# Start-up loads issued earlier and ScalarE's work re-ordered inside a state-space and attention kernel

## The chip, the cores and the metric

The kernel runs on one core of one Trainium2 chip, in one launch. Each core has a matrix engine (PE, with its weight loads as PEld), a vector engine (DVE), a scalar engine (ACT), a general engine (POOL), and a queue engine (SP) that issues transfers. The metric is the device time of one execution in microseconds (us); lower is better. Every time below is in us unless it is marked ns.

## The reference, cut to what matters

The input is 8 batches of 512 tokens with 256 features, all float32. The whole is four residual blocks. The first is a Mamba block, the only one that the change touches together with the gate block behind it:

```python
h = layernorm(x); xz = rmsnorm(h) @ in_proj_w; xi, z = split(xz)
xc = silu(conv1d(xi, 4 taps));  dbc = xc @ x_proj_w
delta = softplus(dbc[:64] @ dt_proj_w + dt_b);  B, C = dbc[64:80], dbc[80:96]
s[t] = exp(delta[t] * A) * s[t-1] + delta[t] * xc[t] * B[t]      # 16 states per feature
y = (sum_n s[t] * C[t] + D * xc) * silu(z);  x1 = ... + y @ out_proj_w
x1 = x1 + relu(layernorm(x1) @ ffn_w1 + b1) @ ffn_w2 + b2
```

```python
for t in range(8):      # a gated recurrence over the batches, on layernorm(x)
    f = sigmoid(x[t] @ wf.T + c @ uf.T + bf); i = sigmoid(x[t] @ wi.T + c @ ui.T + bi)
    c = f * c + i * tanh(x[t] @ wc.T + c @ uc.T + bc)
out = tanh(x @ wo.T + c @ uo.T + bo)
```

An attention block and a second gate block follow.

## The kernel before

Every engine runs one program, in order, and the programs meet in semaphores. A function written with `e.wait_ge` stops its whole engine until the count is there.

**First phase (0 to about 750 us).** A loop `for i in range(NB + 2)` on every engine is a hand-made pipeline over the 8 batches. In iteration i the scan of batch i runs (`s`), the input side of batch i+1 (`mid`), the layer norms of batch i+2 (`front`), the output side and feed-forward layer of batch i-1 (`back`), and the gate of batch i-2 (`gate`). So iterations 2 to 6 hold all five parts or all but `front`; iterations 0 and 1 lack `back` or `gate`, iteration 7 lacks `mid`, and 8 and 9 have no scan. An iteration has 16 steps u, one for each unit of the scan. For unit u, POOL makes `bx` (L1003), ACT makes `decay` (two exponentials, L792), DVE runs two scans (L566) and multiplies by C (L569, the semaphore `hc_dve`). `decay` has two buffers in PSUM, so `decay(n)` waits until DVE is through with unit n-2 (L785 to L789). On ACT, `decay(i, u + 1)` stands ahead of the other work of step u (L883 to L941), and that other work is what the change re-orders.

**The ring of three banks.** All other products of PE go to three PSUM banks in turn. `first_uses` (L60) writes their order out: in iteration 3 it is ..., `gi` x2, `bturn` x2, `xp`, `ffn` x4, `dt` x2, `ffn4` x4, `gc` x2, ... `ring_free` (L341) makes PE wait, ahead of use k, until use k-3 has been emptied by ACT or DVE. So the fourth product `ffn(3)` waits for the emptying of `ffn(0)`, and `ffn4(1)` for that of `dt(0)`. `ffn` and `ffn4` are emptied by `back_relu` (L816), `dt` by `mid_delta` (a softplus, L779), `gi` by `gate_i` (L834), `bturn` by `back_turned` (L808). PE's order (L1200 to L1253) is not changed: ..., `z`, `gi`, `bturn`, `xp`, `sums(0)`, `ffn` 0 to 3, `dt`, `ffn4` 0 to 3, `sums(1)`, ... The `bturn` transposes wait for `back_apply` (L796).

**Table loads.** Exponential, softplus and SiLU need different tables of ACT, and an ACT_TABLE_LOAD stands ahead of each change: one ahead of `silu_z`, one ahead of the next `decay`, one ahead of `mid_delta`, one ahead of the `decay` behind it.

**The start.** SP issues every transfer, in one order, and waits in it. Nothing of the first scan can begin until `ddb[0]` and `bcb[0]` are in: these are broadcast loads (512 KB each into SBUF) of `dd` and `bc`, which the kernel itself writes to DRAM first. `first_bx` (L538) on DVE, at the head of the scan, waits for both. `w_small`, `w_mamba`, `w_ffn`, `w_state` and `w_gate` count the weights in. At the end of `first_batches`, `more_weights` loads w1, w2 (1024 KB each), wx (768 KB) and wo (256 KB); uh (768 KB) and uo (256 KB) are loaded ahead of the `bc` store, and DVE halves them (L645, L646) just ahead of `first_bx`.

**Second phase.** Attention and the second gate block, from about 760 us to the end; it shares no line with the change.

Of the kernel before, what the change touches and what calls it, by code (L numbers as in the profile page):

```python
# [177 lines left out]
def build(nc, t_in, out):  # L178
    ctx = ExitStack()
    with ctx:  # L180
        sem = lambda name: ctx.enter_context(nc.semaphore(name))
# [3 lines left out]
        kn = lambda ap: ap.rearrange("(k p) n -> p k n", p=P)  # L185
# [27 lines left out]
        wx, uh = sb("wx", NF, 3 * D), sb("uh", NF, 3 * D)  # L213
# [74 lines left out]
        second.close()  # L288


        w_small, w_mamba, w_ffn, w_state, w_gate, w_att = (sem(f"w_{n}") for n in ("small", "mamba", "ffn", "state", "gate", "att"))
        dve_own, act_own, pool_own = sem("dve_own"), sem("act_own"), sem("pool_own")
        set_bias, set_A, exp_A, set_pool, c_init = (sem(n) for n in ("set_bias", "set_A", "exp_A", "set_pool", "c_init"))
        x_in, xh_sent = [sem(f"x_in{i}") for i in range(2)], [sem(f"xh_sent{i}") for i in range(4)]
# [67 lines left out]
        def sp_first(e):  # L362
# [12 lines left out]
            def more_weights():  # L375
                e.dma_start(w1, kn(t_in["w1"])).then_inc(w_ffn, 16)
                e.dma_start(w2, kn(t_in["w2"])).then_inc(w_ffn, 16)
                e.dma_start(wx, kn(t_in["wx"])).then_inc(w_gate, 16)
                e.dma_start(wo, kn(t_in["wo"])).then_inc(w_gate, 16)

            def bc_load(b, q):
                e.wait_ge(bc_sent[b % 2], 16 * (b // 2 + 1))
                if b > 0:
                    hc_done(e, b - 1, 2 + q)
                src = bc_dram[b % 2].rearrange("(c s q g) t -> s q c (g t)", c=2, s=SG, q=2)
                for c in range(2):
                    e.dma_start(bcb[q][:, c].rearrange("p g t -> p (g t)"),
                                src[:, q, c].unsqueeze(0).to_broadcast([EB, SG, 2 * L])).then_inc(bc_in[q], 16)
# [15 lines left out]
            def first_batches():  # L404

                e.wait_ge(xh_ok, 1)
                e.dma_start(rows_of(xh_dram[0]), x_front).then_inc(xh_sent[0], 16)
                e.dma_start(uh, kn(t_in["uh"])).then_inc(w_state, 16)
                e.dma_start(uo, kn(t_in["uo"])).then_inc(w_state, 16)
                ring_out(e, "xp", 0, 0)  # L410
                e.dma_start(bc_dram[0], dbc[RANK:NR, :]).then_inc(bc_sent[0], 16)
                dd_first = dd_dram[0].rearrange("(f p) c t -> p f c t", p=P)
                e.wait_ge(du_half, 1)
                e.dma_start(dd_first[:, 0], dd_out[:, 0]).then_inc(dd_half, 16)
                e.wait_ge(du_ok, 1)
                e.dma_start(dd_first[:, 1], dd_out[:, 1]).then_inc(dd_sent, 16)
                bc_load(0, 0)
                for j in range(4):
                    dd_load(0, j)
                bc_load(0, 1)  # L420
                e.wait_ge(xh_sent[0], 16)
                e.dma_start(x_front, x_tile(2)).then_inc(x_in[0], 16)
                e.wait_ge(xh_ok, 2)
                e.dma_start(rows_of(xh_dram[1]), x_back).then_inc(xh_sent[1], 16)
                more_weights()

            first_batches()
            for i in range(NB + 2):
# [58 lines left out]
        def dve_first(e, own):  # L487
# [153 lines left out]
            for f in range(NF):  # L641
                first_delta(f)
            first_sum(1)
            e.wait_ge(w_state, 32)
            e.tensor_scalar(uh, uh, 0.5, None, ALU.mult).then_inc(set_gate, 1)  # L645
            e.tensor_scalar(uo, uo, 0.5, None, ALU.mult).then_inc(set_gate, 1)  # L646
            first_bx()
# [27 lines left out]
        def act_first(e, own):  # L675
# [83 lines left out]
            def silu_x(b):  # L759
                e.wait_ge(conv_ok, 2 * b + 2)  # L760
                if b >= 2:
                    ring_done(e, "out", b - 2, 1)
                    e.wait_ge(du_ok, b - 1)
                e.activation(xc[b % 2], feat(mid0), ACT.Silu).then_inc(xc_ok, 1)
# [67 lines left out]
            def gate_i(b, f):  # L832
                ring_done(e, "gi", b, f)
                e.activation(feat(X1)[:, f, :], ring("gi", b, f), ACT.Tanh, bias=half_bias[:, 2 + f:3 + f], scale=0.5).then_inc(r_act, 1)  # L834
# [44 lines left out]
            for i in range(NB + 2):  # L879
# [3 lines left out]
                for u in range(NUNIT):  # L883
# [10 lines left out]
                    if u == 3 and mid:  # L894
                        silu_z(i + 1)
                        silu_x(i + 1)
                    if u == 3 and back:
                        back_apply(i - 1)
                    if u == 3 and gate:
                        gate_i(i - 2, 0)  # L900
                        gate_i(i - 2, 1)
                    if u == 4 and back:
                        back_turned(i - 1)
                    if u == 6 and mid:
                        mid_dbc(i + 1)
                    if u == 6 and back:
                        back_relu(i - 1, 0)
                        back_relu(i - 1, 1)
                    if u == 7 and back:
                        back_relu(i - 1, 2)  # L910
                        back_relu(i - 1, 3)
                    if u == 7 and mid:
                        for f in range(NF):
                            mid_delta(i + 1, f)
                    if u == 8 and back:
# [137 lines left out]
        def pe_first(e):  # L1053
# [102 lines left out]

            def gate_xwo(b):
                if b == 0:
                    e.wait_ge(w_gate, 32)
                ring_out(e, "gturn", b, 1)  # L1160
                for u in range(2):
                    ring_free(e, "xwo", b, u)
                    token_product(ring("xwo", b, u), u, feat(X0), wo).then_inc(r_pe, 1)
# [1101 lines left out]
```

## Time and profile before

| what | us |
|---|---|
| three runs | 1525.04, 1521.68, 1523.19 |
| median | 1523.19 |
| time of the profiled run | 1525.04 |
| its span in the profile | 1523.3 |
| busy in the span: PE, DVE, ACT, POOL | 1365.3, 1129.6, 857.9, 646.1 |

The span is what the trace covers; the run's own time is 1.7 us longer. Busy shares are means over stages with different limits, so what an edit is worth is read in the stage where it stands. In the rows, L and a number is a line of the kernel, `x4` the number of instructions merged into one row, and a bracket at the end says how long the engine had been idle and who ended that.

### The profile page before, as it was taken

The page shows a single profiled execution, that of the slowest core. Times are in us where ns is not written, and L with a number is a line of the kernel's source. Part 1 is how long each engine was busy: PE and PEld are TensorE (multiplying, and loading weights), DVE is VectorE, ACT ScalarE, POOL GpSimd, SP SyncE. Part 2 cuts the span into 40 slices and gives each one's busy share as a digit, 9 for nine tenths or more (in the row PEclk, how much of TensorE's full clock was granted, in tenths as well). Part 3 has the DMA queues.
Part 4 walks back from the last instruction along what each step waited for, and adds up shares of the span by engine and source line. Part 5 has one row for each costly group of instructions (what it writes and reads, how often), then busy time and mean ns, then how long its engine had stood idle before and what let it go on. Part 6 is the DMA issues. An engine that isn't in the chain of part 4 may idle for free.

```text
span 1523.3 us, 17326 instructions
## 1 busy us (share of the span) xinstructions
PE 1365.3 (90%) x5574; PEld 664.6 (44%) x5574; DVE 1129.6 (74%) x1814; ACT 857.9 (56%) x1488; POOL 646.1 (42%) x387
## 2 busy tenths in 40 slices
PE   6427799999999998999858889999999999999998
PEld 2103445454545555555422334444445454444444
DVE  4889888989899898931278877786868777776335
ACT  6656676767676764531104656556565656555633
POOL 2596969797969685723033212213130222100000
PEclk9757999999999999999957999999999999999999
DMA  4843443434343433012073333343232433330145
GB/s 139 285 143 112 127 151 130 139 134 138 137 137 96 160 139 112 28 42 69 25 168 85 91 79 78 78 98 85 59 96 59 98 72 68 72 71 3 35 143 170
DMA packets 93802, 158.04 MB, mean 104 GB/s; under 512 B 8608, under 2 KB 74720, under 8 KB 90592
## 3 DMA queue, kind: packets, MB, share of 16 engines
q1 hardware_dynamic: 93712, 156.94, 35.7%
q8 instruction: 45, 0.74, 0.2%
q14 instruction: 45, 0.37, 0.1%
HBM read 110.91 MB, written 46.01 MB: 103 GB/s over the span
## 4 chain that ended last, share of the span: by engine, by line
PE 61%; DVE 15%; issue 10%; POOL 6%; ACT 5%; DMA 2%; SPq 0%; POOLq 0%; ACTq 0%; DVEq 0%
PE psum L1070 23%; PE psum L2055 8%; PE psum L1989 7%; PE psum L1963 6%; PE psum L1978 5%; DVE mx L1452 5%; PE psum L1933 4%; DVE psum L566 3%; PE psum L1122 2%; POOL hb L1003 2%; PE psum L1095 1%; DVE middle L549 1%; DVE stats L1428 1%; ACT back L796 1%; PE psum L2150 1%
## 5 line engine op out<-in xcount | busy, mean ns | idle before, releaser
L1703 ACT ACTIVATE pw<-psum 128x512 f32<-128x512 f32 x512 | 302.1, 598 | 274.3 <-PE psum L1978 270.9
L1452 DVE TENSOR_REDUCE mx<-psum 128x1 f32<-128x512 f32 x512 | 344.0, 686 | 151.7 <-PE psum L1963 150.5
L1003 POOL TENSOR_TENSOR hb<-ddb,bcb 128x1024 f32<-128x1024 f32 x127 | 296.6, 2359 | 69.0 <-DVE middle L549 54.5
L566 DVE TENSOR_TENSOR_SCAN psum<-psum,hb 128x512 f32<-128x512 f32 x224 | 261.6, 1213 | 22.9 <-POOL hb L1003 12.2
L1963 PE MATMUL psum<-kp,qp 96*128 96x512 bf16 x512 | 203.6, 403 | 33.0 <-DVE mx L1452 21.6
L792 ACT ACTIVATE psum<-ddb,A_neg 128x512 f32<-128x512 f32 x256 | 165.4, 682 | 84.0 <-DVE hb L569 67.1
L1978 PE MATMUL psum<-qp,kp 99*128 99x512 bf16 x512 | 197.6, 387 | 5.0 <-ACT pw L1703 4.3
L1871 POOL TENSOR_TENSOR rstd<-rstd,neg_half 128x4 f32<-128x4 f32 x16 | 16.3, 1017 | 415.2 <-DVE rstd L1437 415.2
L569 DVE TENSOR_TENSOR hb<-psum,bcb 128x1024 f32<-128x1024 f32 x112 | 137.2, 1225 | 3.9
L1989 PE MATMUL psum<-pw,v_sb 128*32 128x512 f32 x1024 | 124.3, 602 | 0.5 <-ACT pw L1703 0.5
L1070 PE MATMUL psum<-back,w 128*128 128x512 f32 x256 | 114.9, 600 | 4.0 <-ACT back L808 1.9
L1963 PEld LDWEIGHTS psum<-kp,qp 96*128 96x128 bf16 x512 | 50.5, 99 | 144.8 <-DVE mx L1452 65.3
L1978 PEld LDWEIGHTS psum<-qp,kp 99*128 99x128 bf16 x512 | 49.5, 97 | 124.0 <-issue 91.2
L1122 PE MATMUL psum<-hb,sel 128*32 128x512 f32 x512 | 68.8, 659 | 23.5 <-DVE xc L578 11.9
L1070 PE MATMUL psum<-w,gate 128*128 128x256 f32 x384 | 88.1, 379 | 0.0
L1070 PE MATMUL psum<-late,wx 128*128 128x512 f32 x184 | 87.1, 596 | 0.0
L1070 PE MATMUL psum<-c_state,uh 128*128 128x512 f32 x184 | 86.5, 592 | 0.0
L2055 PE MATMUL psum<-second,wx 128*128 128x512 f32 x168 | 86.0, 592 | 0.0
L2055 PE MATMUL psum<-c_state,uh 128*128 128x512 f32 x168 | 85.8, 591 | 0.0
L1070 PEld LDWEIGHTS psum<-back,w 128*128 128x128 f32 x256 | 47.0, 190 | 71.4 <-issue 54.4
L1070 PEld LDWEIGHTS psum<-w,gate 128*128 128x128 f32 x384 | 73.0, 190 | 9.9
L1895 POOL TENSOR_TENSOR attend<-attend,parts_sb 128x1024 f32<-128x1024 f32 x14 | 32.8, 2346 | 87.8 <-ACT parts_sb L1745 87.6
(214 smaller groups left out, 2085.2 us busy)
## 6 DMA issues: line engine op xcount, KB each, us to landing
ddb<-dd SPq DMA_DIRECT2D x64, 512.0 KB, 6.8
bcb<-bc SPq DMA_DIRECT2D x32, 512.0 KB, 6.7
parts<-parts_sb SPq DMA_DIRECT2D x96, 128.0 KB
qp<-parts SPq DMA_DIRECT2D x32, 256.0 KB, 7.8
dd<-dd_out SPq DMA_DIRECT2D x7, 1024.0 KB, 4.9
kp<-parts SPq DMA_DIRECT2D x16, 384.0 KB, 4.7
x_back<-x_dram SPq DMA_DIRECT2D x9, 512.0 KB, 8.4
xh_back<-xh SPq DMA_DIRECT2D x8, 512.0 KB, 3.8
```

The costliest lines, as they stand in the source:

```text
L566: e.tensor_tensor_scan(to[:, g, :], a[:, g, :], h[:, g, :], 0.0, ALU.mult, ALU.add).then_inc(scan_ok, 1)
L569: e.tensor_tensor(h, a, bcb[q][:, 1, :, :], ALU.mult).then_inc(hc_dve, 1)
L792: e.activation(dA[n % 2][:, g, :], ddb[k % NSLOT][:, 0, :], ACT.Exp, scale=A_neg[:, a:a + 1]).then_inc(dA_ok, 1)
L1003: e.tensor_tensor(hb[n % NHB], ddb[k % NSLOT][:, 1:2, :].to_broadcast([P, 2, L]), bcb[q][:, 0, :, :], ALU.mult).then_inc(bx_ok, 2 if n == ...
L1070: ins = e.matmul(to, l, r, start=k == 0, stop=k == len(terms) - 1)
L1122: ins = e.matmul(bank(4)[jj * EB:(jj + 1) * EB, :], sel, h[:, g, :], start=(q == 0 and g == 0), stop=(q == 1 and g == 1))
L1452: used.up(e.tensor_reduce(mx[u % 2][:, n:n + 1], score_bank(used.n), AXIS.X, ALU.max))
L1703: e.activation(pw[n % NPW], bank(5 + n % 2), ACT.Exp, scale=HD ** -0.5).then_inc(exp_ok, 1)
L1963: used.up(e.matmul(score_bank(used.n), qp[u % 3][0:NROW, h, t * P:(t + 1) * P], kp[u % 3][0:NROW, h, :], start=True, stop=True))
L1978: e.matmul(bank(5 + n % 2), kp[u % 3][0:NROW + 3, h, kt * P:(kt + 1) * P], qp[u % 3][0:NROW + 3, h, :], start=True, stop=True).then_inc(st ...
L1989: ins = e.matmul(bank(7)[hh * VW:(hh + 1) * VW, :], v_sb[b % 2][:, kt, f * HU + q * 4 + hh, :], pw[(NSC * u + 4 * g + hh) % NPW], start=kt ...
L2055: ins = e.matmul(misc((name, b, f)), l, r, start=k == 0, stop=k == 3)
```

## The change

Two edits, in SP's order at the start and in ACT's order in every iteration, and one merged semaphore.

At the start, `more_weights` now also loads uh and uo, ahead of wx and wo, and is called right behind the store of `xh`, ahead of the `bc` store. The load of x for batch 2 follows it. Both `bc_load` calls move ahead of the two stores of `dd`. The semaphore `w_state` is gone: DVE's halving of uh and uo waits for `w_gate` at 64, that is for all four gate weights, and so does PE's first `gate_xwo`.

On ACT, the first half of `gate_i` moves ahead of `back_apply`; the first two `back_relu` move from step 6 to step 7, behind `decay(i, 8)`; `mid_delta` moves from step 7 to step 8, behind `decay(i, 9)` and ahead of `back_relu` 4 and 5.

```diff
             def more_weights():
                 e.dma_start(w1, kn(t_in["w1"])).then_inc(w_ffn, 16)
                 e.dma_start(w2, kn(t_in["w2"])).then_inc(w_ffn, 16)
+                e.dma_start(uh, kn(t_in["uh"])).then_inc(w_gate, 16)
+                e.dma_start(uo, kn(t_in["uo"])).then_inc(w_gate, 16)
                 e.dma_start(wx, kn(t_in["wx"])).then_inc(w_gate, 16)
                 e.dma_start(wo, kn(t_in["wo"])).then_inc(w_gate, 16)
...
                 e.wait_ge(xh_ok, 1)
                 e.dma_start(rows_of(xh_dram[0]), x_front).then_inc(xh_sent[0], 16)
-                e.dma_start(uh, kn(t_in["uh"])).then_inc(w_state, 16)
-                e.dma_start(uo, kn(t_in["uo"])).then_inc(w_state, 16)
+                more_weights()
+                e.wait_ge(xh_sent[0], 16)
+                e.dma_start(x_front, x_tile(2)).then_inc(x_in[0], 16)
                 ring_out(e, "xp", 0, 0)
                 e.dma_start(bc_dram[0], dbc[RANK:NR, :]).then_inc(bc_sent[0], 16)
+                bc_load(0, 0)
+                bc_load(0, 1)
                 dd_first = dd_dram[0].rearrange("(f p) c t -> p f c t", p=P)
                 e.wait_ge(du_half, 1)
                 e.dma_start(dd_first[:, 0], dd_out[:, 0]).then_inc(dd_half, 16)
                 e.wait_ge(du_ok, 1)
                 e.dma_start(dd_first[:, 1], dd_out[:, 1]).then_inc(dd_sent, 16)
-                bc_load(0, 0)
                 for j in range(4):
                     dd_load(0, j)
-                bc_load(0, 1)
-                e.wait_ge(xh_sent[0], 16)
-                e.dma_start(x_front, x_tile(2)).then_inc(x_in[0], 16)
                 e.wait_ge(xh_ok, 2)
                 e.dma_start(rows_of(xh_dram[1]), x_back).then_inc(xh_sent[1], 16)
-                more_weights()
...
             first_sum(1)
-            e.wait_ge(w_state, 32)
+            e.wait_ge(w_gate, 64)
...
+                    if u == 3 and gate:
+                        gate_i(i - 2, 0)
                     if u == 3 and back:
                         back_apply(i - 1)
                     if u == 3 and gate:
-                        gate_i(i - 2, 0)
                         gate_i(i - 2, 1)
                     if u == 4 and back:
                         back_turned(i - 1)
                     if u == 6 and mid:
                         mid_dbc(i + 1)
-                    if u == 6 and back:
-                        back_relu(i - 1, 0)
-                        back_relu(i - 1, 1)
                     if u == 7 and back:
-                        back_relu(i - 1, 2)
-                        back_relu(i - 1, 3)
-                    if u == 7 and mid:
+                        for c in range(4):
+                            back_relu(i - 1, c)
+                    if u == 8 and mid:
                         for f in range(NF):
                             mid_delta(i + 1, f)
                     if u == 8 and back:
...
                 if b == 0:
-                    e.wait_ge(w_gate, 32)
+                    e.wait_ge(w_gate, 64)
```

## Rows read from the trace of the kernel before

**Rows 1.** The page, busy time by engine.
```profile
PE 1365.3 (90%) x5574; PEld 664.6 (44%) x5574; DVE 1129.6 (74%) x1814; ACT 857.9 (56%) x1488; POOL 646.1 (42%) x387
```

**Rows 2.** Busy time by stretch: PE, PEld, DVE, ACT, POOL, clock, DMA share, GB/s.
```profile
250.00:330.00 80.00, 79.30 (x296) 42.52 (x294) 73.13 (x92) 56.66 (x98) 65.62 (x41) 1.00 0.43 138
```

**Rows 3.** The chain that ended last, 0 to 330 us: start, length, what.
```profile
37.18 8.28 DMA ddb<-dd
45.49 1.24 DVE hb L538
...
161.46 2.32 POOL front L980
...
219.50 16.31 PE psum L1070 x36
```

**Rows 4.** Timeline of PE in iteration 3: start, length, then the group.
```profile
298.21 7.34 PE L1070 MATMUL psum<-back,w 128*128 128x512 f32 x16
305.48 1.98 PE L1070 MATMUL psum<-dbc,w_dt 64*128 64x512 f32 x4
307.39 7.13 PE L1070 MATMUL psum<-back,w 128*128 128x512 f32 x16
314.45 1.92 PE L1122 MATMUL psum<-hb,sel 128*32 128x512 f32 x16
```

**Rows 5.** Timeline of ACT in iteration 3.
```profile
290.95 2.08 ACT L796 ACTIVATE back<-xh_back,bg_nb,bg_rs 128x256 f32<-128x256 f32 x4
292.94 1.24 ACT L834 ACTIVATE late<-psum,half_bias 128x512 f32<-128x512 f32 x2
...
303.49 1.30 ACT L792 ACTIVATE psum<-ddb,A_neg 128x512 f32<-128x512 f32 x2 [0.55 <-DVE hb L569]
304.73 0.67 ACT L816 ACTIVATE gate<-psum,vec 128x512 f32<-128x512 f32 x1
...
306.29 1.28 ACT L779 ACT_TABLE_LOAD   x1
307.58 1.26 ACT L779 ACTIVATE dd_out<-psum,vec 128x512 f32<-128x512 f32 x2
```

**Rows 6.** Timeline of DVE in iteration 3.
```profile
307.39 1.22 DVE L569 TENSOR_TENSOR hb<-psum,bcb 128x1024 f32<-128x1024 f32 x1
```

**Rows 7.** Timeline of SP's DMA queue at the start.
```profile
19.72 0.37 SPq L407 DMA_DIRECT2D xh<-x_front  x1
...
20.69 0.74 SPq L409 DMA_DIRECT2D uo<-uo_dram  x1
31.48 0.34 SPq L411 DMA_DIRECT2D bc<-dbc  x1
...
44.00 5.55 SPq L377 DMA_DIRECT2D w<-w_dram  x1
```

**Rows 8.** DMA issues in six short windows: KB each, us to landing.
```profile
uo<-uo_dram SPq DMA_DIRECT2D x1, 256.0 KB, 5.3
...
bc<-dbc SPq DMA_DIRECT2D x1, 64.0 KB, 1.6
...
w<-w_dram SPq DMA_DIRECT2D x1, 1024.0 KB, 14.1
...
w<-w_dram SPq DMA_DIRECT2D x1, 1024.0 KB, 16.2
...
bcb<-bc SPq DMA_DIRECT2D x1, 512.0 KB, 7.5
...
ddb<-dd SPq DMA_DIRECT2D x1, 512.0 KB, 3.9
```

**Rows 9.** Timeline of PE in iteration 7.
```profile
623.35 1.98 PE L1070 MATMUL psum<-back,w 128*128 128x512 f32 x4 [1.56 <-ACT gate L816]
```

**Rows 10.** Busy time by stretch, iterations 7 and 9.
```profile
620.00:630.00 10.00, 8.44 (x32) 3.02 (x31) 9.90 (x10) 6.27 (x10) 9.51 (x5) 1.00 0.01 2
720.00:730.00 10.00, 6.61 (x15) 3.26 (x16) 2.62 (x4) 3.71 (x7) 5.19 (x2) 0.68 0.00 0
```

More of the change, by code:

```diff
@@ L288, in build @@
         second.close()
-        w_small, w_mamba, w_ffn, w_state, w_gate, w_att = (sem(f"w_{n}") for n in ("small", "mamba", "ffn", "state", "gate", "att"))
+        w_small, w_mamba, w_ffn, w_gate, w_att = (sem(f"w_{n}") for n in ("small", "mamba", "ffn", "gate", "att"))
         dve_own, act_own, pool_own = sem("dve_own"), sem("act_own"), sem("pool_own")
```

## The prediction

> **What bounds the kernel now.** I read the page's busy times first, in which PE leads [rows 1], and then those by stretch. The reader is to see that from 250 to 330 us PE is busy 79.3 of 80 us at full clock while every other engine has slack [rows 2]. So in iterations 2 to 6 a wait put into PE's path is paid in full, and an engine that is only made quicker gives nothing. Next the chain that ended last [rows 3]: at the start it stands in one transfer, `ddb`, until 45.45, and the first instruction behind it is DVE's `first_bx` at 45.49; in iteration 1 it goes through POOL (front, 161.46); from 219.50 on it is PE. Then the timelines of PE, ACT and DVE in iteration 3, for the six stations that the change re-orders [rows 4 to 6], and SP's issues with their landings at the start [rows 7, 8].
>
> **The first two relus.** In iteration 3 the four `ffn` products start at 298.21 and `dt` at 305.48, so one takes 7.27 / 4 = 1.82, and `ffn(3)` starts near 298.21 + 3 x 1.82 = 303.66 [rows 4]. It needs the bank of `ffn(0)`. Now `back_relu(0)` has emptied that well before. After the change relu 0 stands behind `decay(8)`, which waits for DVE and runs from 303.49 to 304.79; the change takes nothing away from that wait, since DVE's order is the same. The relu then takes the place that relu 2 has now, 304.73 to 305.40 [rows 5]. `ffn(3)` starts at 305.45: PE stands 1.8. What hid the relu was the time in which ACT waited for DVE (0.55 in that row), and this is given up.
>
> **Softplus behind one more decay.** `ffn(3)` then ends at 305.45 + 1.82 = 307.27, relu 3 at 307.95, and the `dt` products (1.91, from 305.48 to 307.39) at 309.18; `ffn4(0)` takes 7.06 / 4 = 1.77, until 310.94 [rows 4]. ACT goes to `decay(9)`, which waits until DVE is through with unit 7: 307.39 + 1.22 = 308.61 [rows 6]. With 1.30 for it (the length of `decay(8)`) ACT is free at 309.97, the table load takes 1.28, until 311.25, and the first softplus 0.63 (half of 1.26), until 311.9 [rows 5]. `ffn4(1)` needs the bank of `dt(0)` and could have started at 310.94: PE stands 1.0 more. Three more products of 1.77 end at 317.25, where `sums(1)` starts; it starts at 314.45 now [rows 4]. So an iteration grows by 317.25 - 314.45 = 2.8.
>
> What is late next: `decay(10)` comes behind softplus, relus 4 and 5, the front norm and a table load, some 2 to 3 us later than now, and so do DVE's units 10 to 13. PE's next uses of them, `sums(2)` and `sums(3)`, have themselves moved by 2.8, so I add nothing. At the next iteration's head every engine is tied to PE again by the gate products, so the 2.8 comes back each time. Iterations 2 to 6 have `mid` and `back` and a full PE: 5 x 2.8 = 14.0.
>
> The load starts at 306.29 and the softplus behind it at 307.58, 1.29 later, so a switch costs no more than its own 1.28 here [rows 5]. The Trainium skill (ScalarE: Activation LUTs, What ACT_TABLE_LOAD costs) puts a drain of about 1.38 us on top, some 2.66 in all; by that the softplus of each of the five iterations would end 1.38 later, and an estimate from that page would make the sum some 7 us larger. The trace does not agree, and the measurement decides.
>
> **Half of `gate_i` ahead of `back_apply`.** `back_apply` runs from 290.95 to 293.03 and the two gate activations take 0.62 each [rows 5]. Swapped, `bturn` starts about 0.5 later on PE, but `ffn(0)` behind it waits for `back_turned`, whose time is the same since the three together are as long as before. It leaves at most 0.2 on PE, ahead of the 1.8, which then shrinks by it: nothing in the sum. The most it could give back is the same 0.2 per iteration, 1 us in all.
>
> **Other iterations.** In iteration 1 the chain goes through POOL [rows 3], whose next need from ACT is the front norm; by the same count it is ready about when it is now, and I add nothing (bounds 0 and 1.5, one decay with its wait). The same for iteration 0. In iteration 7 there is no softplus, and PE waits 1.56 for relu 4 before the last `ffn4` product anyway [rows 9]. The 1.8 of relu 0 falls into this wait: I add 1.8 - 1.56 = 0.3. Iterations 8 and 9 have no decay to hide behind: nothing.
>
> **The start.** Now uo, issued at 20.69, is in at 26.0 (5.3 later), and the `bc` store, issued at 31.48 into an empty queue, at 33.1 (1.6 later) [rows 7, 8]. The landings come in order of issue. w1 is issued at 43.40, just ahead of w2 at 44.00, and lands 14.1 later, at 57.5; w2 lands 16.2 after 44.00, at 60.2: 2.7 us for 1024 KB [rows 7, 8]. After the change 3072 KB more (w1, w2, wx, wo) and x for batch 2 (512 KB) stand ahead of the `bc` store: 3.5 x 2.7 = 9.5 us behind 26.0, so 35.5, and `bc` lands near 35.6, 2.5 later than now. SP itself is not late for it: the 5.55 that it stands in one issue [rows 7] is the price of a full queue, and one or two such fit between 20.7 and 31.5. Then four `bcb` loads stand ahead of the `dd` store, where the store is ahead now. The first takes 3.9 (the landing of a broadcast load into an idle queue), the others 1.35 each at the rate of the weights: 35.6 + 3.9 + 4.0 = 43.5. The `dd` half store adds 1.35 (44.9), the second half 1.35 more, and `ddb[0]`, issued at about 44.9 behind it, lands 3.9 later if the second half hides in the latency, and 5.2 if not: 48.8 to 50.1, or 49.5. That is 49.5 - 45.5 = 4.0 later, and the chain from 45.49 on has no slack: +4.0. Bounds: with no backlog at all, 33.1 + 3.9 + 4.0 + 1.35 + 3.9 = 46.3, +0.8. The worse end takes the second `bcb` load: it lands 7.5 after its issue, 3.1 behind the first, instead of 1.35 [rows 8]. Two such give 3.5 more, +7.5; I round to +8.
>
> The wait of DVE for four weights instead of two is hidden: they are in near 35.5, and DVE then waits for `ddb` anyway. Without that cover it would cost what the weights are late. What the early weights free is nothing on the path: w1 and w2 are first used in iteration 1, when the whole scan of batch 0 is over.
>
> **Sum.** 14.0 + 0.3 + 4.0 = 18.3. Against the profiled span of 1523.3 that is 1541.6. That run itself took 1525.04; the median of the three shown is 1523.19, so the forecast is 1523.19 + 18.3 = 1541.5. For the bounds of 2.8: with the softplus wait hidden 1.8, and with both waits one DVE or POOL delay (0.5 each, as the 0.55 in [rows 5]) longer, 3.8. Low 5 x 1.8 + 0.8 = 9.8, or 1533; high 5 x 3.8 + 0.3 + 8 = 27.3, or 1550.5.
>
> **Rivals.**
> - The order of ACT is nearly free and only the start costs: DVE would have to reach unit 6 about 1.8 earlier against PE once PE is slower. Against it: DVE's scans of an iteration start behind the gate state, which waits for PE. Then +4 to +8, so 1527 to 1531.
> - The delay of `decay(10)` is not hidden, and DVE becomes a second bound: DVE is busy 73.1 of 80 us [rows 2], so it has 7 us of slack, of which 2 to 3 are taken. If the rest is in the wrong place, 2 more per iteration: 1541.5 + 10 = 1551.
> - PE's clock falls in the new pauses. In a stretch of iteration 7 with the pause of 1.56 it stayed at 1.00; in iteration 9 it had a mean of 0.68 over 10 us in which PE was busy 6.6, so part of the time it was at the lower of its two levels (1.2 of 2.4 GHz), a loss of 3.2 us [rows 9, 10]. Five such losses give 1541.5 + 16 = 1557.5. The Trainium skill (TensorE: Matmul & The Clock Gate, Part 1) says that the clock goes by how busy the engine has lately been, which would make this the outcome; iteration 7 shows that a pause like the new ones need not do it.
> - Faster: the start gains instead of losing. SP now stands 5.55 in one weight issue at 44.00, and later `ddb` loads queue behind 3072 KB of weights. If the first scans were waiting on those, taking the weights out would give back up to 5.5, and if relu 0 cost nothing the kernel would be at 1518 to 1521. It decides only if `bc` still lands by 33.5 and both PE waits vanish; the chain shows no such DMA wait past 45.49 [rows 3].
> - Nothing measurable: each of the two edits is hidden by cover that I took as used up, within 0.2% (3 us).
>
> **How the numbers follow.** Forecast with both parts: 0.62. Start alone: 0.12. DVE a second bound: 0.12. Clock: 0.05. Faster: 0.04. No change that can be measured: 0.05. A measurement of this kernel can tell about 0.2%, or 3 us. The range 1529 to 1552 takes in both bounds and half of the start-alone case, and leaves out the clock, no change and faster. Slower by over 0.2% holds 0.91, within 0.2% 0.05, faster 0.04.
>
> **What would show it.** In the changed kernel's timeline of iteration 3 PE should show a pause ahead of the fourth `ffn` product, ended by ACT's relu, of about 1.6 to 1.8, and one of about 1.0 ahead of the second `ffn4` product, ended by ACT's softplus; the iteration should last 81.5, where it lasts 78.7 now (the `ffn` products of iteration 2 start at 219.50 in the chain, those of iteration 3 at 298.21 [rows 3, 4]). `first_bx` should start at 49.5. The forecast is wrong if `decay(8)` comes earlier against PE, if PE's clock drops below 1.00 in iterations 2 to 6, or if the `bcb` loads land much quicker or slower than 1.35 apart.

## The result and the profile after

| | before | after |
|---|---|---|
| median of four runs | 1522.64 | 1547.88 |
| lowest and highest | 1521.68, 1525.04 | 1544.58, 1549.55 |
| the profiled run and its span | 1525.04, 1523.3 | 1547.51, 1545.7 |

The ratio is 1.0161, with a 95% interval of 1.0139 to 1.0182: slower by 25.2 us in the medians and by 22.4 in the two profiled spans. The forecast was 18.3 (1541.5, range 1529 to 1552), so the time is in the range and 6.4 us above the point. Three executions in a much slower state (1665 to 3014 us) are left out of every time and ratio below.

The busy line hardly moves [rows 1]; PE has 5.0 us more, at the same number of matmuls. The stretch from 250 to 330 us says more: PE's 79.30 of 80 has become 76.43, and its clock is still 1.00 [rows 2]. First the page's busy line of the changed kernel, then its busy time by stretch (PE, PEld, DVE, ACT, POOL, clock, DMA share, GB/s).

```profile
PE 1370.3 (89%) x5574; PEld 665.7 (43%) x5574; DVE 1130.0 (73%) x1814; ACT 858.3 (56%) x1488; POOL 645.9 (42%) x387
```
```profile
250.00:330.00 80.00, 76.43 (x285) 40.51 (x284) 70.47 (x89) 54.41 (x94) 62.63 (x39) 1.00 0.40 133
```

**The pauses.** PE in iteration 3 of the changed kernel, which answers to [rows 4]:

```profile
302.44 1.09 PE L1063 MATMUL psum<-ident,back 128*128 128x128 f32 x8 [0.35 <-ACT back L796]
...
307.03 5.59 PE L1068 MATMUL psum<-back,w 128*128 128x512 f32 x12
314.24 1.99 PE L1068 MATMUL psum<-back,w 128*128 128x512 f32 x4 [1.62 <-ACT back L816]
316.15 1.98 PE L1068 MATMUL psum<-dbc,w_dt 64*128 64x512 f32 x4
318.06 1.99 PE L1068 MATMUL psum<-back,w 128*128 128x512 f32 x4
321.06 5.42 PE L1068 MATMUL psum<-back,w 128*128 128x512 f32 x12 [1.01 <-ACT dd_out L779]
```

Where before ran 16 `ffn` matmuls, four more for `dt` and 16 for `ffn4` without a gap, there are two gaps now: 1.62 ahead of the fourth `ffn` product, ended by ACT's relu, and 1.01 ahead of the second `ffn4` product, ended by ACT's softplus. A third of 0.35 stands ahead of the `bturn` transposes. ACT in the same iteration [rows 5]:

```profile
312.28 1.30 ACT L792 ACTIVATE psum<-ddb,A_neg 128x512 f32<-128x512 f32 x2 [1.70 <-DVE hb L569]
313.52 1.24 ACT L816 ACTIVATE back<-psum,vec 128x512 f32<-128x512 f32 x2
...
317.71 1.30 ACT L792 ACTIVATE psum<-ddb,A_neg 128x512 f32<-128x512 f32 x2 [0.76 <-DVE hb L569]
319.03 1.28 ACT L779 ACT_TABLE_LOAD   x1
320.32 1.26 ACT L779 ACTIVATE dd_out<-psum,vec 128x512 f32<-128x512 f32 x2
```

`decay(8)` now waits 1.70 for DVE (0.55 before) with a relu behind it for which PE stands still. The table load at 319.03 is followed by the softplus at 320.32, 1.29 later as before. The Trainium skill (ScalarE: Activation LUTs, What ACT_TABLE_LOAD costs) has a drain on top of the load; the trace does not show one here either.

DVE's last product ahead of `decay(9)`, the one at 317.71, ends at 317.61 [rows 6]:

```profile
316.39 1.22 DVE L569 TENSOR_TENSOR hb<-psum,bcb 128x1024 f32<-128x1024 f32 x1
```

**The start.** SP's queue in the changed kernel, which answers to [rows 7]:

```profile
25.44 1.16 SPq L412 DMA_DIRECT2D x_front<-x_dram  x1
31.58 0.34 SPq L414 DMA_DIRECT2D bc<-dbc  x1
35.98 2.52 SPq L389 DMA_DIRECT2D bcb<-bc  x4
```

With the weights in front of it SP stands at most 1.16 in one issue ahead of the `bc` store, and issues that store at 31.58 (31.48 before). The landings of the first and the last `bcb` load (KB each, us from issue to landing), which answer to [rows 8]:

```profile
bcb<-bc SPq DMA_DIRECT2D x1, 512.0 KB, 5.2
...
bcb<-bc SPq DMA_DIRECT2D x1, 512.0 KB, 8.2
```

And its chain, with [rows 3] to compare:

```profile
31.58 4.38 DMA bc<-dbc
...
38.54 8.86 DMA dd<-dd_out
...
47.41 3.76 DMA ddb<-dd
...
51.20 1.24 DVE hb L538
```

The chain has gained two members ahead of `ddb`: the `bc` store, and the `dd` store behind four `bcb` loads. `first_bx` stands at 51.20 in place of 45.49.

**The account.** The `gate` transposes at the head of iterations 2, 7 and 8 and the first product with `uo`, at which the first phase ends, mark the way.

| mark | before | after | difference | gained there |
|---|---|---|---|---|
| `first_bx` | 45.49 | 51.20 | 5.71 | 5.71 |
| head of iteration 2 | 195.32 | 201.41 | 6.09 | 0.38 |
| head of iteration 7 | 585.06 | 605.80 | 20.74 | 14.65 = 5 x 2.93 |
| head of iteration 8 | 659.73 | 681.68 | 21.95 | 1.21 |
| first product with `uo` | 751.11 | 771.82 | 20.71 | -1.24 |
| end of the span | 1523.3 | 1545.7 | 22.4 | 1.7 |

Iterations 2 to 5 take 81.64 each where they took 78.71, and iteration 6, which has no `front`, 77.82 where it took 74.89: each of the five is 2.93 longer. The 1.21 and the -1.24 are two rows that ran partly at PE's lower clock level: `w_out` in iteration 7 (6.77 in place of 5.62) and the first `wx` products of iteration 9 (5.40 in place of 6.63). The last 1.7 lies in the second phase, whose code is the same; the experiments come to it. First these two rows in the kernel before, then PE in iterations 7 and 9 of the changed kernel, of which the second row answers to [rows 9]:

```profile
590.02 5.62 PE L1070 MATMUL psum<-w_out,xc 128*128 128x256 f32 x16 [3.87 <-DVE xc L578]
...
724.50 6.63 PE L1172 MATMUL psum<-late,wx 128*128 128x512 f32 x8 [0.71 <-ACT late L825]
```

```profile
610.77 6.77 PE L1068 MATMUL psum<-w_out,xc 128*128 128x256 f32 x16 [3.87 <-DVE xc L578]
...
638.44 7.13 PE L1068 MATMUL psum<-back,w 128*128 128x512 f32 x16 [1.83 <-ACT back L816]
...
746.45 5.40 PE L1170 MATMUL psum<-late,wx 128*128 128x512 f32 x8 [0.74 <-ACT late L825]
```

### The profile page after: what moved, and what is told of

Its sections match the earlier page's. It is cut to its first block, busy times and chain, and to the rows that moved or that the text cites. A ratio compares the mean times of both kernels' runs of the same rounds, so it can differ in the third digit from the quotient of the medians.

```text
span 1545.7 us, 17326 instructions
## 1 busy us (share of the span) xinstructions
PE 1370.3 (89%) x5574; PEld 665.7 (43%) x5574; DVE 1130.0 (73%) x1814; ACT 858.3 (56%) x1488; POOL 645.9 (42%) x387
## 4 chain that ended last, share of the span: by engine, by line
PE 57%; DVE 17%; issue 11%; POOL 7%; ACT 4%; DMA 3%; SPq 0%; POOLq 0%; ACTq 0%; DVEq 0%
PE psum L1068 20%; PE psum L2053 8%; PE psum L1987 7%; PE psum L1961 6%; PE psum L1976 5%; DVE mx L1450 5%; DVE psum L566 4%; PE psum L1931 4%; PE psum L1120 2%; POOL hb L1001 2%; PE psum L1093 1%; DVE hb L569 1%; DVE middle L549 1%; POOL x_back L1012 1%; ACT psum L792 1%
## 5 line engine op out<-in xcount | busy, mean ns | idle before, releaser
L1068 PEld LDWEIGHTS psum<-back,w 128*128 128x128 f32 x256 | 46.1, 189 | 88.1 <-issue 49.4
```

What stands on the lines that cost most here:

```text
L1068: ins = e.matmul(to, l, r, start=k == 0, stop=k == len(terms) - 1)
```

## The experiments

Each is the kernel before with part of the change or with another start. A ratio is against the kernel before in runs on the same chip, with its 95% interval. The seven profiles that have the start of the kernel before show `first_bx` at 45.12 to 46.65, so a difference of about 1 us in it is not read.

**1. The three moves on ACT without the start.** The three ACT hunks of the change, nothing of SP:

```diff
+                    if u == 3 and gate:
+                        gate_i(i - 2, 0)
...
+                        for c in range(4):
+                            back_relu(i - 1, c)
...
+                    if u == 8 and mid:
```

> The start as before, all three moves on ACT as in the changed kernel. Theory A (the two parts of the change are separate and add: PE pauses in iterations 2 to 6, and a late first scan): an iteration lasts 81.65 us as in the changed kernel, so 5 x 2.93 = 14.7 us over before, and the first scan starts at 45.5. Ratio near 1.0097. Theory B (the ACT order costs only in company with the changed start, through the scans' phase against PE): an iteration stays near 78.7 and the time within 3 us of before.

Measured: 1542.38, ratio 1.0125 (1.011 to 1.014). `first_bx` at 46.65, 81.65 per iteration, first phase 15.5 longer. ACT's part is 5 x 2.94, as theory A had it. The whole is 19.3 longer in the medians, against its 14.7: the second phase is longer too, which experiments 7 to 12 take up.

**2. The start without ACT.** All hunks of SP and of `w_gate`, nothing of ACT:

```diff
+                more_weights()
+                e.wait_ge(xh_sent[0], 16)
+                e.dma_start(x_front, x_tile(2)).then_inc(x_in[0], 16)
                 ring_out(e, "xp", 0, 0)
                 e.dma_start(bc_dram[0], dbc[RANK:NR, :]).then_inc(bc_sent[0], 16)
+                bc_load(0, 0)
+                bc_load(0, 1)
```

> ACT's order as before, SP's order at the start as in the changed kernel. Theory A: first_bx starts at 51.2 as in the changed kernel, iterations last 78.7, and the whole is 5.7 to 6 us over before, ratio 1.004. Theory B (the late start is made good behind it, as no weight load stands in SP's queue from 44 to 55 us any more): within 3 us of before.

Measured: 1531.13, ratio 1.0058 (1.0042 to 1.0075). `first_bx` at 50.00, 4.5 later. By the head of iteration 2 it is 7.8, more than either theory had. The second pair of scans waits 1.45 for POOL's `bx` and is 6.0 late, and the third starts at 62.94, 6.9 late. DVE of this kernel:

```profile
50.00 1.23 DVE L538 TENSOR_TENSOR hb<-ddb,bcb 128x1024 f32<-128x1024 f32 x1 [10.06 <-DMA ddb<-dd]
...
56.31 2.35 DVE L566 TENSOR_TENSOR_SCAN psum<-psum,hb 128x512 f32<-128x512 f32 x2 [1.45 <-POOL hb L1003]
```

Its iterations last 78.72, as before. The first phase is 8.2 longer. With the 15.5 of experiment 1 that would be 23.7, and the whole change has 20.7. Of the 3.0 between them 2.5 lies ahead of iteration 2, where the two kernels are 0.8 and 7.8 late and the whole change 6.1; beside 0.5 further on, the two edits add.

**3. The first two relus alone.**

```diff
-                    if u == 6 and back:
-                        back_relu(i - 1, 0)
-                        back_relu(i - 1, 1)
                     if u == 7 and back:
-                        back_relu(i - 1, 2)
-                        back_relu(i - 1, 3)
+                        for c in range(4):
+                            back_relu(i - 1, c)
```

> Only the first two back_relu moved behind decay(8); softplus and gate_i as before. Theory A (a pause on PE is as long as the emptying of its bank is late, and only that): a pause of 1.8 us ahead of the fourth ffn product, none ahead of ffn4(1), since the softplus would be done at 309.9 of iteration 3 and PE asks for the bank at 310.9. An iteration lasts 80.5, the whole is 9 us over before. Theory C (ACT is the second bound and each move costs its full displacement, 1.3 to 2.6 us): more than 81 per iteration and a second pause.

Measured: 1532.20, ratio 1.0065 (1.005 to 1.008); 80.61 per iteration, +1.90. PE of this kernel, where only the first gap is left:

```profile
300.07 5.63 PE L1067 MATMUL psum<-back,w 128*128 128x512 f32 x12
307.32 1.98 PE L1067 MATMUL psum<-back,w 128*128 128x512 f32 x4 [1.62 <-ACT back L816]
```

From the first `ffn` product to the fourth it takes 307.32 - 300.07 = 7.25. The prediction had 305.45 - 298.21 = 7.24.

**4. Softplus alone.**

```diff
-                    if u == 7 and mid:
+                    if u == 8 and mid:
                         for f in range(NF):
                             mid_delta(i + 1, f)
```

> Only mid_delta moved behind decay(9); relus and gate_i as before. Theory A (the latest emptying decides, and a first pause shortens the second): relu 3 ends at 306.3, decay(9) must wait for DVE until 308.7, softplus ends at 311.9 as in the full change, and PE asks for the bank at 309.2, so the one pause is 2.7 us and an iteration lasts 81.4 to 81.6: alone it costs as much as all three moves, 14 us. Theory D (the costs add: 1.8 for the relus, 1.0 for the softplus): a pause of 1.0, 79.7 per iteration, 5 us.

Measured: 1540.69, ratio 1.0119 (1.0098 to 1.0139); 81.67 per iteration, +2.96. Alone it costs as much as all three moves together. PE and then ACT of this kernel:

```profile
309.81 1.98 PE L1070 MATMUL psum<-back,w 128*128 128x512 f32 x4
314.48 5.42 PE L1070 MATMUL psum<-back,w 128*128 128x512 f32 x12 [2.69 <-ACT dd_out L779]
```
```profile
311.13 1.30 ACT L792 ACTIVATE psum<-ddb,A_neg 128x512 f32<-128x512 f32 x2 [2.44 <-DVE hb L569]
```

One gap of 2.69 stands where the change has 1.62 and 1.01. The second `ffn4` product starts 314.48 - 276.45 = 38.03 behind the head of iteration 3 here, and 321.06 - 283.04 = 38.02 in the changed kernel. That moment is a deadline which DVE sets through `decay(9)`. A wait of PE ahead of it, such as the relu's 1.62, is taken out of the wait for it. The costs 1.90 and 2.96 do not add.

**5. The early weights alone.** `more_weights` has uh and uo; the `bc_load` calls stay behind the `dd` stores.

```diff
+                more_weights()
+                e.wait_ge(xh_sent[0], 16)
+                e.dma_start(x_front, x_tile(2)).then_inc(x_in[0], 16)
                 ring_out(e, "xp", 0, 0)
                 e.dma_start(bc_dram[0], dbc[RANK:NR, :]).then_inc(bc_sent[0], 16)
```

> Of the changed start only the weight loads (and x for batch 2) ahead of the bc store; the dd stores stay ahead of the bcb loads, ACT as before. Theory A (the first scan is set by the dd store standing behind four bcb loads, and the weights add only their backlog at the bc store): bc lands at 35.9 instead of 33.1, but the bcb loads are then issued within 0.5 us of where they were (35.85), so first_bx starts at 45.5 to 46.5 and the whole is 0 to 1 us over before. Theory F (the weights alone cost the late start): first_bx at 48 to 51, 3 to 5 us over.

Measured: 1523.40, ratio 1.0005 (0.9996 to 1.0014). `first_bx` at 45.54, as before. SP of this kernel:

```profile
35.84 0.33 SPq L419 DMA_DIRECT2D dd<-dd_out  x1
36.21 1.28 SPq L389 DMA_DIRECT2D bcb<-bc  x2
37.53 3.38 SPq L403 DMA_DIRECT2D ddb<-dd  x4
```

`bc` stands behind 3.5 MB here too, but SP waits for the second `dd` half until 35.84 anyway, and that hides it. The first phase of the profiled run still ends at 752.62, 1.5 later than before, and its second phase (769.1) is one of the short ones described below; the time shows neither.

**6. The bc loads ahead of the dd stores, alone.**

```diff
                 e.dma_start(bc_dram[0], dbc[RANK:NR, :]).then_inc(bc_sent[0], 16)
+                bc_load(0, 0)
+                bc_load(0, 1)
...
-                bc_load(0, 0)
                 for j in range(4):
                     dd_load(0, j)
-                bc_load(0, 1)
```

> Of the changed start only the two bc_load calls ahead of the dd stores; the weights stay late, ACT as before. Theory A: four broadcast loads of 512 KB land ahead of the dd store (in the changed kernel 5.2, 6.8, 7.1 and 7.8 us after their issues, the dd store 8.9), so with bc in at 33.1 the dd store lands near 44.5 and ddb[0] 3.8 us later: first_bx at 48 to 48.5, and the whole 3 to 5 us over before. Theory F: first_bx at 45.5, no change.

Measured: 1527.18, ratio 1.0034 (1.0021 to 1.0048), `first_bx` at 48.23. SP of this kernel:

```profile
33.35 2.52 SPq L387 DMA_DIRECT2D bcb<-bc  x4
...
36.65 0.70 SPq L418 DMA_DIRECT2D dd<-dd_out  x1
44.36 2.46 SPq L401 DMA_DIRECT2D ddb<-dd  x4
```

The loads alone cost `first_bx` 2.7, the weights alone nothing, both 4.5 to 5.7: the late `bc` costs only when something that waits for it stands ahead of the `dd` stores.

**7. The gate half alone.**

```diff
+                    if u == 3 and gate:
+                        gate_i(i - 2, 0)
                     if u == 3 and back:
                         back_apply(i - 1)
                     if u == 3 and gate:
-                        gate_i(i - 2, 0)
                         gate_i(i - 2, 1)
```

> Only the first gate_i moved ahead of back_apply. Theory A: bturn starts 0.5 later but ffn waits for back_turned, whose time does not move; an iteration lasts 78.7 to 78.9, the whole within 1 us of before. Theory C (ACT is a second bound, a displacement of 0.6 is paid): 79.3 per iteration, 3 us over.

Measured: 1524.96, ratio 1.0016 (1.0006 to 1.0025). An iteration lasts 78.48, 0.23 less, and the first phase ends at 748.87, 2.2 earlier. Yet the whole is 2.8 longer in the medians. The gain is more than given back in the second phase.

**8. A start meant to be shorter.** Only the B half of the first `bcb` load stands ahead of the `dd` stores, with a semaphore of its own; `ddb[0]` comes next, the C half behind it.

```diff
+                bc_load(0, 0, (0,))
...
-                bc_load(0, 0)
-                for j in range(4):
+                dd_load(0, 0)
+                bc_load(0, 0, (1,))
+                for j in range(1, 4):
                     dd_load(0, j)
```

> A version that should beat before: ACT's order as before. The B half of bcb (all that first_bx needs) is loaded first, ahead of the dd stores, ddb[0] next, and the C half behind it with its own wait on DVE ahead of the first multiply by C. In the kernel before, that C half stands ahead of ddb[0] and takes 3.1 us of the queue. Theory A (the first scan is set by what stands in the transfer queue ahead of ddb[0]): first_bx at 42 to 43, 2.5 to 3.5 us earlier, and the whole 2.5 to 3.5 us under before, ratio 0.998. Theory G (the gain is given back behind it, in the wait for the C half or ddb[1]): first_bx earlier but the whole within 1 us of before.

Measured: 1523.47, ratio 1.0012 (1.0002 to 1.0021). `first_bx` comes at 42.85, 2.6 earlier, and nothing of it is left three units on. DVE of this kernel:

```profile
42.85 1.23 DVE L543 TENSOR_TENSOR hb<-ddb,bcb 128x1024 f32<-128x1024 f32 x1 [3.29 <-DMA ddb<-dd]
45.26 2.35 DVE L571 TENSOR_TENSOR_SCAN psum<-psum,hb 128x512 f32<-128x512 f32 x2 [1.19 <-ACT psum L799]
...
49.79 2.35 DVE L571 TENSOR_TENSOR_SCAN psum<-psum,hb 128x512 f32<-128x512 f32 x2 [0.93 <-POOL hb L1013]
```

The scans now wait for ACT's first `decay` (1.19) and POOL's `bx` (0.93). The third pair of scans starts at 56.41, where it started at 56.01, and the first phase ends at 752.77, 1.7 later than before. That is theory G.

**9 and 10. The gate half with the early weights, and with the start of 8.** The diff of 7 with that of 5, and with that of 8.

> The gate_i swap together with the early weights, all else as before. What is asked: whether the 2.2 us that the swap alone gave back in the first phase can be kept, and what sets the length of the second phase, which the change does not touch (773.5 to 773.9 us in the three profiles with the swap, 772.1 to 772.2 or 769.1 to 769.3 in the seven without). Theory A (the swap gives 0.23 in each of five iterations and 1.1 in iterations 7 and 8; each profile draws one of three lengths of the second phase, whatever the swap): first phase ends at 752.6 - 2.2 = 750.4, second phase 769.1, 772.2 or 773.8; whole span 1519.5 to 1524.2, from 3 below to 1 above the kernel before. Theory B (the swap itself brings the longest second phase): span 750.4 + 773.8 = 1524.2, about 1 above the kernel before. Were the second phase 769.1, B falls and the kernel is some 2 to 3 us faster than before.

> The gate_i swap together with the start in which the B half of the first bcb load and ddb[0] come first; all else as before. The same question as for the swap with the early weights, at another time at which the second phase begins. Theory A: first_bx at 42.9, first phase ends at 752.8 - 2.2 = 750.6, second phase 769.1, 772.2 or 773.8; whole span 1519.7 to 1524.4. Theory B (the swap brings the longest second phase): 1524.4. If this and the other one are both below the kernel before by 2 us or more, the swap is a gain; if both have a second phase of 773 or more, the swap's gain in the first phase is always given back in the second.

Measured: 1524.65, ratio 1.0016 (1.0005 to 1.0026), and 1525.88, ratio 1.0023 (1.0011 to 1.0034). Again the first phase ends 1.9 and 1.4 earlier than before (749.17, 749.67), and the second lasts 773.6 and 773.7 in the profiles, as theory B had it.

**11 and 12. The gate half in iterations 2 to 6 alone, and in 7 and 8 alone.**

```diff
+                    if u == 3 and gate and i < 7:      # 12: i >= 7
+                        gate_i(i - 2, 0)
                     if u == 3 and back:
                         back_apply(i - 1)
                     if u == 3 and gate:
-                        gate_i(i - 2, 0)
+                        if i >= 7:                     # 12: i < 7
+                            gate_i(i - 2, 0)
                         gate_i(i - 2, 1)
```

> Half of gate_i ahead of back_apply in iterations 2 to 6 alone; iterations 7 and 8 keep the order of before. In 36 runs of the five kernels that have the swap in all iterations, what lies behind the end of the first phase lasts 774.0 us (median); in 87 runs of the seven kernels without it 769.3 to 769.7. Theory E (the swap of iterations 7 and 8 moves the point at which PE's clock falls, in the head of iteration 7 and in iteration 9, and the second phase pays for it): iterations 2 to 6 are 0.23 shorter each, the first phase ends 1.3 earlier, at 749.8, w_out and the first wx products of iterations 7 and 9 look as in before (5.6 and 6.6 us), the rest lasts 769.6, and the kernel is 1.2 us faster than before, ratio 0.999. Theory F (it is the swap in iterations 2 to 6, or the time at which the second phase begins): the rest lasts 774, and the ratio is 1.0015 to 1.0025.

> Half of gate_i ahead of back_apply in iterations 7 and 8 alone; iterations 2 to 6 keep the order of before. Theory E (this is what moves the fall of PE's clock): iterations 2 to 6 last 78.71 as before, the first wx products of iteration 9 take 5.2 to 5.4 us in place of 6.6, the first phase ends at 750.2, the rest lasts 774.0, ratio 1.002 to 1.003. Theory F (it is the swap in iterations 2 to 6, or the time at which the second phase begins): the rest lasts 769.6, ratio 0.9995 to 1.000.

Measured: 1523.70, ratio 1.0001 (0.9991 to 1.0011), and 1522.76, ratio 0.9996 (0.9987 to 1.0005). Theory E falls. Experiment 11 has the shorter first phase (748.45) and, with iterations 7 and 8 as before, still the long second phase (773.4 in the profile); experiment 12 has neither (750.84 and 769.1). That is theory F's reading of the phases, but not its ratio of 1.0015 to 1.0025: the shorter first phase pays back most of the longer second one. No kernel here has an interval that lies wholly below 1.

**What the second phase lasts.** Every run has its span. Where the first phase ends is known of the profiled run only; if that is taken for all runs of the same kernel, what is left of each span is:

| kernels | runs | median | middle half |
|---|---|---|---|
| the six with the gate half ahead in iterations 2 to 6, the changed kernel among them | 47 | 773.9 | 773.2 to 775.3 |
| the other seven variants | 49 | 769.5 | 769.0 to 770.8 |
| the kernel before, beside the experiments | 73 | 770.1 | 768.5 to 770.8 |

So the second phase is some 4 us longer with that swap, whatever the start and the rest of ACT's order. Single runs overlap: with it they reach down to 770.1, without it up to 776.3, and experiment 4, without it, has a median of 771.7 in four runs. The time at which the second phase begins does not decide it in the profiles: experiments 1 and 4 begin it at 766.57 and 767.19, and it lasts 773.9 and 769.3. The profiles say where. Each fence has the 12 us in iteration 9 from 30 us ahead of the first `uo` product on, and then 80 and 80 us from that product on, for experiment 12 also the 540 us behind them; first experiment 12, then experiment 11:

```profile
720.84:732.84 12.00, 9.76 (x21) 4.52 (x22) 1.49 (x3) 2.76 (x6) 4.02 (x2) 0.72 0.00 0
750.84:830.84 80.00, 52.69 (x160) 21.21 (x160) 62.28 (x120) 20.35 (x35) 26.24 (x14) 0.70 0.55 132
830.84:910.84 80.00, 72.92 (x365) 28.30 (x364) 63.34 (x135) 48.77 (x87) 18.26 (x10) 0.96 0.35 81
910.84:1450.84 540.00, 524.76 (x2528) 243.75 (x2527) 381.79 (x776) 315.32 (x560) 90.77 (x45) 1.00 0.30 69
```
```profile
718.45:730.45 12.00, 8.52 (x22) 4.08 (x22) 2.63 (x4) 3.96 (x8) 5.53 (x2) 0.86 0.00 0
748.45:828.45 80.00, 53.96 (x157) 21.85 (x157) 61.31 (x119) 19.40 (x33) 26.23 (x14) 0.68 0.56 132
828.45:908.45 80.00, 70.58 (x342) 26.48 (x345) 62.84 (x124) 47.65 (x86) 16.56 (x8) 0.94 0.36 80
```

The changed kernel, in the first two of these places:

```profile
741.82:753.82 12.00, 8.52 (x22) 4.00 (x22) 2.63 (x4) 3.95 (x8) 5.31 (x2) 0.86 0.00 0
771.82:851.82 80.00, 54.02 (x156) 21.90 (x156) 61.00 (x118) 19.11 (x33) 26.23 (x14) 0.68 0.55 132
```

The reader is to look at the clock and at the number of matmuls in equal stretches. In iteration 9 the clock is 0.86 against 0.72: the fall to the lower of the two levels (1.2 of 2.4 GHz) comes later there, and the first phase gains from it. The same window has 0.86 in all six kernels with the swap in iterations 2 to 6 and 0.72 in all eight without it, and the first `wx` products take 5.17 to 5.40 there against 6.63 to 6.77. In the 160 us behind, the clock is a little lower (0.68 and 0.94 against 0.70 and 0.96), and PE gets through 157 + 342 matmuls in place of 160 + 365. From there on nothing is lost: PE is busy 524.76 of 540 at full clock in experiment 12, and the same 524.76 in experiment 11. The changed kernel has the rows of experiment 11. The Trainium skill (TensorE: Matmul & The Clock Gate, Part 1) has it that the gate follows how busy PE has been recently; the rows agree in that the clock is 1.00 in the full stretches and below it only where PE has pauses. Why a swap in iterations 2 to 6 moves a fall in iteration 9 is not shown.

The lower clock is only part of the loss. Measured from the first `uo` product, experiment 11 is behind experiment 12 by 0.8 at 103 us, by 1.1 at 119 us and by 4.4 at 132 us, and stays at that. Between 119 and 132 us stand these rows, of experiment 12 and then of experiment 11:

```profile
870.92 3.22 PE L1992 MATMUL psum<-pw,v_sb 128*32 128x512 f32 x16
875.32 0.27 DVE L1467 TENSOR_TENSOR nm<-nm,nm_parts 32x128 f32<-32x128 f32 x1
875.69 2.14 POOL L1898 TENSOR_TENSOR attend<-attend,parts_sb 128x1024 f32<-128x1024 f32 x1 [3.03 <-ACT parts_sb L1748]
```
```profile
869.43 1.92 PE L1992 MATMUL psum<-pw,v_sb 128*32 128x512 f32 x16
872.90 2.12 POOL L1898 TENSOR_TENSOR attend<-attend,parts_sb 128x1024 f32<-128x1024 f32 x1 [1.51 <-ACT parts_sb L1748]
873.04 2.12 DVE L1467 TENSOR_TENSOR nm<-nm,nm_parts 32x128 f32<-32x128 f32 x1
876.07 0.39 PE L1966 MATMUL psum<-kp,qp 96*128 96x512 bf16 x1 [2.29 <-DVE mx L1455]
```

In experiment 12 this small DVE instruction (0.27) is over before POOL's begins. In experiment 11 it begins 0.14 behind POOL's and ends 0.14 behind its end, 1.85 longer, and PE waits 2.29 for the DVE instruction that follows. All 14 profiles go one way or the other. Six have the short form, PE's 16 products ahead of it partly at the lower level (3.2 to 3.3), and a second phase of 769.1 to 769.3. The other eight have the long form, these products at full level (1.92), and a second phase of 772.1 to 773.9: the six with the swap, and also the kernel before (772.2) and experiment 6 (772.1). So the long form is not peculiar to the swap; what only the profiles with the swap have is another 1.2 to 1.8. The lower level itself is not saved there: it comes with the next 16 such products, 12 us later, which take 3.36 in experiment 11 and 1.92 in experiment 12.

## Why the prediction came out as it did

**The first two relus: right.** The gap was to be 1.6 to 1.8 and ended by the relu; it is 1.62, and the distance between the first and the fourth `ffn` product came out within 0.01 in experiment 3.

**Softplus: right, and small by 0.13.** The gap of 1.0 is 1.01. An iteration grew by 2.93, where the prediction had 2.8. The deadline on DVE stands 0.15 behind where the prediction put it (311.9; measured 38.02 behind the head of the iteration, which is 274.03 + 38.02 = 312.05 in the kernel before), and that is the 0.13. Experiment 4 shows what the prediction's order of working hid: it gave 1.8 to the relus and 1.0 to softplus, but softplus alone costs 2.96. By experiments 3 and 4 the relus put back save nothing while softplus stays (81.67 against 81.65), and softplus put back saves 1.0 (80.61). Five iterations: 14.65 measured, 14.0 predicted.

**Iteration 7: mis-sized, with no effect.** Predicted 0.3. The fourth `ffn` product waits there 1.83 for relu 0, and the wait of 1.56 for relu 4 is gone, as expected; of the 1.21 by which the iteration is longer, 1.15 is `w_out` at the lower clock, and 0.06 is left.

**The start: the step that was too small.** Predicted +4.0, measured +5.7 at `first_bx` and +6.1 at the head of iteration 2. The `bc` store landed at 35.98 (predicted 35.6). Then the term of the four `bcb` loads failed: 3.9 for the first and 1.35 for each other, so all in at 43.5. They took 5.2 for the first and were in at 37.89 + 8.2 = 46.1, so 10.1 from the first issue instead of 7.9: 1.3 more in the first load and 0.9 more in the other three. The rate of the weight loads does not carry to these four; whether because they are broadcast or because of what else stood in the queue is not shown. The `dd` store landed at 47.4 (predicted 44.9), 1.3 behind the last `bcb` load, as the 1.35 had it. `ddb` took 3.8 (predicted the middle of 3.9 and 5.2). In sum 51.2 in place of 49.5, within the bounds of +0.8 and +8; experiment 2, with the same start, has 50.0. The rest of that step held: the weights alone cost nothing at `first_bx`, and DVE's wait for four of them is hidden (experiment 5). A stand of SP like the 5.55, for which the prediction left room once or twice ahead of the `bc` store, did not come (at most 1.16). That a later `bc` matters only because the `bcb` loads now stand ahead of the `dd` store is shown by experiments 5 and 6.

**The gate half: the step that failed.** The prediction gave it nothing in the sum, at most a gain of 0.2 per iteration. For iterations 2 to 6 this held: alone it gives 0.23 per iteration, and in the changed kernel nothing (81.65 with it in experiment 1, 81.67 without it in 4), because the deadline of softplus takes it up. The sum then left the second phase as it was. It is some 4 us longer with this swap. The bounds were not drawn for such a term; that the time still lies inside them is luck as far as this term goes. Of the 25.2 by which the medians differ, the first phase has 20.7, and the second 773.9 against 770.1 or so, 3.8; 0.7 is not accounted for. The profiled run of before was one with a long second phase (772.2), which is why the profiled spans differ by only 22.4.

**The rivals.** The order of ACT nearly free: refuted, its part is 14.7. DVE a second bound at 2 more per iteration: refuted by 2.93. The clock falling in the new pauses at 16 us: refuted for iterations 2 to 6, where it stays at 1.00 (as in the row for 250 to 330 us, and in the mean from 202 to 605). But the rival looked in the wrong place only: in stretches that no edit touches the place of the fall moved, and some 4 us were lost there. Between experiments 12 and 11, 1.85 of them is a DVE instruction that meets one of POOL's; how much of the rest is the clock alone is not separated. The prediction had no price on that. Faster, and nothing measurable: refuted by the ratio.

## What to carry to other kernels

When two waits stand ahead of one deadline, price each alone and both together, and find who sets the deadline: here moving the relus back would gain nothing while softplus stays late. In a queue of transfers ask of each what waits for it further down the same order: a store that is late costs nothing until something that needs it is put in front of the critical one. And a gain of a few tenths in a loop is not a gain of the kernel until the stretches behind it, where the clock changes level, have been timed too. Where untouched code changes its length, compare two profiles instruction by instruction: part of what looks like the clock may be one long instruction of another engine.

## What the runs showed of the hardware

Moving one short activation of ACT in iterations 2 to 6, with no matmul added or removed, changed the place at which PE's clock fell in iteration 9 (0.86 in place of 0.72, six profiles against eight) and lengthened untouched code that begins some 160 us further on by about 4 us (773.9 against 769.5). In the single kernel, too, spans are not of one length: the 73 of the kernel before leave 767.8 to 776.3 for the second phase.

A small DVE instruction can last as long as one of POOL's beside it. A TENSOR_TENSOR of 32x128 took 0.27 by itself and 2.12 or 2.13 where it began inside POOL's TENSOR_TENSOR of 2.12, ending 0.13 to 0.15 behind it (eight profiles of eight; the other six, where the two do not overlap, have 0.27). Another of this line takes 1.80 in all 14 profiles and a CAST next to it 2.18 to 2.20 in place of 0.21; they too begin inside an instruction of POOL and end 0.07 to 0.15 behind it.

What draws one length or another within a kernel, and by which way the swap acts on it, stays open; only the profiled runs show clock and rows.
